# Routed experts in tiles of 64 or 32 rows, ordered by token count, with the shared network cut into 32 units

**Trace summary.** How to read it: one execution, slowest core, us unless ns; L and a number is a source line. 1 busy time by engine, 2 the same in 40 slices (tenths; PEclk the granted TensorE clock), 3 DMA queues, 4 the chain that set the end, 5 groups by cost and what they waited for, 6 DMA issues and landing times.

```text
span 1116.1 us, 13075 instructions
## 1 busy us (share of the span) xinstructions
PE 993.6 (89%) x4992; PEld 466.5 (42%) x4992; DVE 392.2 (35%) x812; ACT 289.8 (26%) x570; POOL 38.4 (3%) x51
## 2 busy tenths in 40 slices
PE   5988689888889997947999999999999999999971
PEld 2434345554644443322444444444444444444420
DVE  1717557777744666772011010111111110111102
ACT  2515335544527666320110110100101001010000
POOL 0000000000000000002000000000000000000003
PEclk9999979999899999988999999999999999999996
DMA  9164844444450002454999999999999999999674
GB/s 350 53 170 157 295 118 121 109 128 136 167 226 1 1 0 88 179 193 180 385 380 380 379 402 380 379 388 381 388 387 382 388 385 375 400 381 389 223 277 155
DMA packets 108421, 286.21 MB, mean 256 GB/s; under 512 B 6368, under 2 KB 10848, under 8 KB 108384
## 3 DMA queue, kind: packets, MB, share of 16 engines
q1 hardware_dynamic: 99072, 270.25, 66.5%
q0 software_dynamic: 2720, 8.92, 2.3%
q10 hardware_dynamic: 6592, 6.56, 1.7%
HBM read 260.27 MB, written 25.43 MB: 256 GB/s over the span
## 4 chain that ended last, share of the span: by engine, by line
PE 70%; DVE 10%; ACT 5%; issue 5%; DMA 5%; SPq 3%; POOL 1%; ACTq 0%; POOLq 0%; DVEq 0%
PE ps L1271 20%; PE ps L1284 10%; PE ps L1293 5%; PE ps L1297 5%; PE ps L1289 5%; PE ps L1033 4%; PE ps L1007 4%; PE ps L990 3%; PE ps L1106 2%; PE ps L1122 2%; DMA kq_parts<-q_lo 1%; PE ps L1093 1%; SPq L287 1%; DMA qst<-kq_parts 1%; PE ps L1204 1%
## 5 line engine op out<-in xcount | busy, mean ns | idle before, releaser
L1271 PE MATMUL ps<-ring,xeT 128*64 128x512 f32 x1088 | 246.6, 601 | 2.3 <-ACT xeT L573 2.3
L952 DVE TENSOR_TENSOR rows<-rows,ps 128x512 f32<-128x512 f32 x32 | 22.0, 687 | 356.3 <-PE ps L1271 356.3
L1271 PEld LDWEIGHTS ps<-ring,xeT 128*64 128x64 f32 x1088 | 76.2, 138 | 149.4 <-issue 144.3
L1284 PE MATMUL ps<-ring,heT 128*64 128x256 f32 x1088 | 124.9, 382 | 1.6 <-DVE heT L974 1.6
L1284 PEld LDWEIGHTS ps<-ring,heT 128*64 128x64 f32 x1088 | 75.1, 137 | 60.7 <-issue 24.3
L559 ACT COPY ye<-ps 128x256 f32<-128x256 f32 x32 | 11.9, 373 | 329.1 <-PE ps L1284 329.1
L1007 PE MATMUL ps<-xT,wp_s 128*128 128x512 f32 x192 | 83.3, 592 | 0.8 <-ACT xT L427 0.8
L466 ACT ACTIVATE pr<-ps,nmx 128x128 f32<-128x128 f32 (+3 forms) x128 | 66.5, 525 | 49.5 <-DVE nmx L742 49.4
L1093 PE MATMUL ps<-kst,qst 128*128 128x128 f32 (+3 forms) x128 | 58.6, 517 | 20.3 <-DMA qst<-kq_parts 16.7
L1289 PE MATMUL ps<-w_shared,tables 128*128 128x512 f32 x128 | 61.3, 623 | 12.0 <-DVE tables L948 12.0
L741 DVE TENSOR_REDUCE mx<-ps 128x2 f32<-128x256 f32 (+3 forms) x64 | 52.6, 822 | 53.3 <-PE ps L1096 53.2
(11 more groups left out here) (186 smaller groups left out, 1030.6 us busy)
## 6 DMA issues: line engine op xcount, KB each, us to landing
ring<-in_rg SPq DMA_DIRECT2D x34, 2048.0 KB, 9.1
ring<-in_ru SPq DMA_DIRECT2D x34, 2048.0 KB, 12.2
ring<-in_rd SPq DMA_DIRECT2D x34, 2048.0 KB, 11.3
kst<-kq_parts SPq DMA_DIRECT2D x32, 256.0 KB, 4.5
qst<-kq_parts SPq DMA_DIRECT2D x32, 256.0 KB, 4.3
xs_sorted<-zero SPq DMA_DIRECT2D x24, 256.0 KB, 4.8
xe<-xs_sorted POOLq DMA_DIRECT2D x18, 256.0 KB, 5.6
ys_sorted<-ye ACTq DMA_DIRECT2D x68, 64.0 KB, 5.7
```

Source lines behind the costliest of these rows:

```text
L1271: last = mm(ps[CAP * half:CAP * half + CAP, bank, :], xeT[:, k, j * CAP:(j + 1) * CAP], w[:, k, half * 512:(half + 1) * 512], start=(k == ...
L1284: last = mm(ps[CAP * half:CAP * half + CAP, 6, 0:256], heT[:, c % 4, (c // 4) * CAP:(c // 4 + 1) * CAP], w[:, c, half * 256:(half + 1) * 2 ...
```

**Starting point.**

- median of three runs: 1120.37 us (1117.36 to 1122.55)
- span of the profiled execution: 1116.1 us
- PE busy: 993.6 us (89%)
- DVE, ACT busy: 392.2 us, 289.8 us
- moved by DMA: 286.21 MB, mean 256 GB/s
- weight loads of the experts: 34 of each part, 2048 KB each
- chain that ended last: PE 70%, DVE 10%, ACT 5%, issue 5%, DMA 5%

**Task.**

```python
b, s, h = hidden_states.shape            # 2 x 512 tokens, H = 512, after a layer norm
x = hidden_states.reshape(-1, h)
shared_out = _swiglu(x, shared_gate_w, shared_up_w, shared_down_w)     # I = 1024
logits = x @ gate_w                                                    # E = 32
topk_ids = jnp.argmax(logits, axis=-1)
topk_val = jnp.max(logits, axis=-1)
scores = jax.nn.sigmoid(topk_val)[:, None]
xs = x * scores
tokens_per_expert = jnp.zeros((E,), jnp.int32).at[topk_ids].add(1)
order = jnp.argsort(topk_ids)
sorted_x = xs[order]
g = _grouped_mm(sorted_x, routed_gate_w, tokens_per_expert)
u = _grouped_mm(sorted_x, routed_up_w, tokens_per_expert)
d = _grouped_mm(jax.nn.silu(g) * u, routed_down_w, tokens_per_expert)
inv = jnp.argsort(order)
return (shared_out + d[inv]).reshape(b, s, h)
```

**Change tried.** The number of tokens of each expert is ranked on the chip. Experts 0 and 1 come first, with 64 rows each, since their weights are asked for before the ranks are known; then come two experts with 128 rows (two tiles), twelve with 64 and sixteen with 32, by falling count, and the weights are asked for in that order. A tile of 32 rows is worked in four column groups of 32, each with a quarter of the output columns. Rows beyond the capacity still go to extra tiles behind the others. The shared network is cut into 32 units of 256 tokens by 128 hidden columns, with the weights as the stationary operand, so that its hidden rows need no transposes; four units run ahead of the first tile and the rest by a fixed list after certain tiles. All weights are laid out so that a partition's part is one run in HBM (16 KB for each part of an expert, where it was rows of 4 or 2 KB). The loops over experts are unrolled.

```diff
-CAP = 64
-XTRA = TOK // CAP - 1
...
+TILE, HALF_TILE = 64, 32
+FIXED, BIG, MID = 2, 2, 12
+CAPS = (TILE,) * FIXED + (2 * TILE,) * BIG + (TILE,) * MID + (HALF_TILE,) * (E - FIXED - BIG - MID)
+ROW = [sum(CAPS[:p]) for p in range(E)]
+MAIN = sum(CAPS)
+GROUPS = MAIN // P
...
+TILES = [(p, min(c, TILE), ROW[p] + o) for p, c in enumerate(CAPS) for o in range(0, c, TILE)]
+LAST = {p: n for n, (p, _, _) in enumerate(TILES)}
...
+        CHUNKS = I // P
+        UNITS_SH = [(quarter, c) for quarter in range(NT // 2) for c in range(CHUNKS)]
+        EARLY = 4
+        PER_TILE = [0] * (FIXED + 2 * BIG) + [0 if j % 3 == 2 else 1 for j in range(MID)] + [2 if j % 4 == 1 else 1 for j in range(16)]
+        FILLED = [EARLY + sum(PER_TILE[:n]) for n in range(len(TILES) + 1)]
+        assert FILLED[-1] == len(UNITS_SH)
+        def fillers(n):
+            return range(FILLED[n], FILLED[n + 1])
...
                 w, view, done = ((rg, w_gate, ld_gate), (ru, w_up, ld_up), (rd, w_down, ld_down))[part]
-                sp.dma_start(view(ring[j]), w[e, :, :].rearrange("a (k p) n -> p (a k) n", p=P)).then_inc(done[j], 16)
+                n = (I, I, D)[part]
+                sp.dma_start(view(ring[j]), w[e, :, :].rearrange("a p (k n) -> p (a k) n", n=n)).then_inc(done[j], 16)
...
-            with sp.Fori(0, E // 2 - 1) as i:
-                for j in range(2):
-                    for part, used in enumerate((ex_g, ex_u, ex_y)):
-                        sp.wait_ge(used, i * 2 + j + 3)
-                        load_expert(bass.ds(i * 2 + j + 2, 1), j, part)
             sp.wait_ge(rt_tab, 1)
+            for p in range(FIXED, E):
+                e = sp.value_load(ovi[0:1, XTRA + 1 + p:XTRA + 2 + p], min_val=0, max_val=E - 1)
+                for part, used in enumerate((ex_g, ex_u, ex_y)):
+                    sp.wait_ge(used, LAST[p - 2] + 1)
+                    load_expert(bass.ds(e, 1), p % 2, part)
...
-            for j in range(2):
-                load_pair(j, slice(j * P, (j + 1) * P))
-            with pool.Fori(0, NT - 1) as i:
-                for j in range(2):
-                    pool.wait_ge(ex_tr, i * 2 + j + 1)
-                    load_pair(j, bass.ds(i * (2 * P) + (j + 2) * P, P))
+            for g in range(GROUPS):
+                if g >= 2:
+                    pool.wait_ge(ex_tr, g - 1)
+                load_group(g, slice(g * P, (g + 1) * P))
...
+            count = ps[:, RANK_BANK, NT * E:NT * E + E]
+            key, place_of, base, over, jump, work, total = (ecnt[:, j, :] for j in range(7))
+            step(nc.vector.scalar_tensor_tensor(out=key, in0=count, scalar=float(E), in1=consts[:, C_KEY:C_KEY + E],
+                                                op0=ALU.mult, op1=ALU.add))
+            step(nc.vector.tensor_tensor(outranks, ecnt[:, 0:1, :].broadcast_to([P, E, E]),
+                                         key.rearrange("p (e o) -> p e o", o=1).broadcast_to([P, E, E]), ALU.is_gt))
+            step(nc.vector.tensor_reduce(place_of, outranks, AX.X, ALU.add))
...
+                if t % 4 == 2:
+                    hidden_shared(t // 4)
...
+            for half in range(2):
+                step(nc.vector.tensor_tensor(perm, ecnt[:, 1:2, :].broadcast_to([P, E // 2, E]),
+                                             iota[:, half * E // 2:(half + 1) * E // 2].rearrange("p (e o) -> p e o", o=1)
+                                             .broadcast_to([P, E // 2, E]), ALU.is_equal))
+                step(nc.vector.tensor_tensor(perm, perm, iota.rearrange("p (o e) -> p o e", o=1).broadcast_to([P, E // 2, E]), ALU.mult))
+                first = XTRA + 1 + half * E // 2
+                step(nc.vector.tensor_reduce(ovs[:, first:first + E // 2], perm, AX.X, ALU.add))
+                hidden_shared(2 + half)
...
-            def tile_up(j, w, bank):
+            def tile_up(size, r, w, bank):
+                width = I * size // P
                 for k in range(KD):
-                    for half in range(2):
-                        last = mm(ps[CAP * half:CAP * half + CAP, bank, :], xeT[:, k, j * CAP:(j + 1) * CAP],
-                                  w[:, k, half * 512:(half + 1) * 512], start=(k == 0), stop=(k == KD - 1))
+                    for g in range(P // size):
+                        last = mm(ps[g * size:(g + 1) * size, bank, 0:width], xeT[:, k, r:r + size],
+                                  w[:, k, g * width:(g + 1) * width], start=(k == 0), stop=(k == KD - 1))
                 return last
...
-            def tile_down(w):
+            def tile_down(size, w):
+                width, blocks = D * size // P, 4 * size // TILE
                 for c in range(I // P):
-                    for half in range(2):
-                        last = mm(ps[CAP * half:CAP * half + CAP, 6, 0:256], heT[:, c % 4, (c // 4) * CAP:(c // 4 + 1) * CAP],
-                                  w[:, c, half * 256:(half + 1) * 256], start=(c == 0), stop=(c == I // P - 1))
+                    part, block = divmod(c, blocks)
+                    for g in range(P // size):
+                        last = mm(ps[g * size:(g + 1) * size, Y_BANK, 0:width], heT[:, block, part * size:(part + 1) * size],
+                                  w[:, c, g * width:(g + 1) * width], start=(c == 0), stop=(c == I // P - 1))
                 return last
...
+            def shared_down(m):
+                quarter, c = UNITS_SH[m]
+                if c == 0 and quarter:
+                    pe.wait_ge(sh_x, 2 * quarter)
+                pe.wait_ge(sh_h, m + 1)
+                for t in range(2):
+                    last = mm(ps[:, t, :], hsT[m % 2][:, t * P:(t + 1) * P], w_down(w_shared)[:, c, :],
+                              start=(c == 0), stop=(c == CHUNKS - 1))
+                last.then_inc(sh_d, 1)
+            def shared(m):
+                quarter, c = UNITS_SH[m]
+                if m:
+                    shared_down(m - 1)
+                tokens = slice(2 * P * quarter, 2 * P * (quarter + 1))
+                for half, w in enumerate((w_gate(w_shared), w_up(w_shared))):
+                    for k in range(KD):
+                        last = mm(ps[:, S_BANK, 256 * half:256 * half + 256], w[:, k, c * P:(c + 1) * P], xT[:, k, tokens],
+                                  start=(k == 0), stop=(k == KD - 1))
+                last.then_inc(sh_up, 1)
+            pe.wait_ge(ld_shared, 48)
+            pe.wait_ge(ln_xT, 3 * NT)
+            for m in range(EARLY):
+                shared(m)
+            rows_transposed(0)
+            gate(0)
+            up(0)
+            for n in range(len(TILES)):
+                if n + 1 < len(TILES):
+                    gate(n + 1)
+                hidden_transposed(n)
+                if n + 1 < len(TILES):
+                    up(n + 1)
+                if opens_group(n + 2):
+                    rows_transposed(TILES[n + 2][2] // P)
+                down(n)
+                for m in fillers(n):
+                    shared(m)
+            shared_down(len(UNITS_SH) - 1)
...
+    def rows_first(w):
+        w = np.asarray(w)
+        w = w.reshape(*w.shape[:-2], w.shape[-2] // P, P, w.shape[-1])
+        return np.swapaxes(w, -3, -2).reshape(*w.shape[:-3], P, -1)
...
+        "rg": rows_first(L0_ffn_routed_gate_w), "ru": rows_first(L0_ffn_routed_up_w), "rd": rows_first(L0_ffn_routed_down_w),
```

More of the change, by code:

```diff
@@ L15 @@
 HB = P // HD
-CAP = 64
-XTRA = TOK // CAP - 1
-SLOTS = (E + XTRA + 1) * CAP
 WORDS = 12288
+TILE, HALF_TILE = 64, 32
[4 more added lines that the diff above has]
+GROUPS = MAIN // P
+XTRA = 16
+SLOTS = -(-(MAIN + (XTRA + 1) * TILE) // P) * P
+TILES = [(p, min(c, TILE), ROW[p] + o) for p, c in enumerate(CAPS) for o in range(0, c, TILE)]
+LAST = {p: n for n, (p, _, _) in enumerate(TILES)}
+STORES = [2 if size == TILE else 4 for _, size, _ in TILES]
+STORED = [16 * sum(STORES[n % 4:n:4]) for n in range(len(TILES))]
+ALL_STORED = [16 * sum(STORES[j::4]) for j in range(4)]
 GU = KD * I
@@ L24 @@
 COLS = 29
-C_IDENT, C_MASK, C_IOTA = 0, 128, 256
-CONSTS = 288
+C_IDENT, C_MASK, C_IOTA, C_KEY = 0, 128, 256, 288
+CONSTS = 320
 MASKED = -1.0e30
@@ L141, in perceiver_layer @@
         heT = place("heT", 32768, [4, P])
-        hsT = place("hsT", 33280, [4, P])
+        ge = place("ge", 33280, [512])
         xe = [place(f"xe{j}", 33792 + 512 * j, [D]) for j in range(2)]
         xeT = place("xeT", 34816, [KD, P])
-        hs = place("hs", 35328, [512])
+        he = place("he", 35328, [512])
         ye = [place(f"ye{j}", 35840 + 256 * j, [256]) for j in range(4)]
-        ge, he, sgt = rows[:, 0, :], rows[:, 1, :], zero[:, :]
+        outranks = place("outranks", 35840, [E, E])
+        hsT = [rows[:, 0, 256 * j:256 * j + 256] for j in range(2)]
+        sgt = zero[:, 0:256]
         fin = [place(f"fin{t}", 8192 + 512 * t, [D]) for t in range(NT)]
@@ L191, in perceiver_layer @@
         sc_done = [sem(f"sc_done{t}") for t in range(NT)]
-        ld_shared, xs_cp = sem("ld_shared"), sem("xs_cp")
```

(206 more changed lines are left out.)

177 lines of the change are left out of this document (45 added, 132 removed).

**After the run.** The kernel now needs 6.7% less time.

The changed kernel takes 1043.20 us (median of five, 1041.53 to 1049.61) where the kernel before takes 1119.41 (1113.11 to 1122.55): a ratio of 0.9335, 95% interval 0.931 to 0.936. The profiled execution is the longest of the five.

A forecast was written before the change was run, and what follows sets the result against it. The loads were to bound the expert stage: start at 522, 4 for the first buffer, 483 of loads, 6 lost at wide experts, 2 for the last product and 22.7 behind give 1040 us profiled, 1044 as median; predicted 1043, between 1024 and 1068.

The forecast's parts named there:

- TensorE sets the end before, the loads lie just behind: Expert stage of the kernel before: TensorE busy 100 of 100 us ends last, loads at 384 GB/s, hardly below 392.
- The two wide experts absorb the extra tiles, worth 34.6 us: Behind the expert loop: the two extra tiles' 34.6 us and two loads go, taken in by the two wider experts.
- that gap at 6 us: Expert loop: 6 us of loading lost while the two wide experts hold their buffers.
- A 32-row tile costs half of a 64-row tile, if four column groups overlap: TensorE in the expert stage: a 64-row tile at most 8.2 + 3.6 us and about 1 of transposes, 32 rows half.
- at most 484: TensorE's work in the changed expert stage: 18 x 12.8 + 16 x 6.4 + 28 x 5.4 us at most.
- The loads set the end afterwards, at 405 GB/s: Changed expert stage: loads of 30 experts and some rows become the limit, 483 us at an estimated 405 GB/s.
- 483 + 6: Changed expert loop: 483 us of loads plus 6 us lost while the wide experts hold their buffers.
- the 392 that the forecast started from: GB/s of a stretch of loads at the start, at which the changed expert stage's loads would last 499 us.
- The stage starts 4 us later, for the ranking: Start of the expert stage: the first tile begins at 522 us, 4 us later because of the ranking.
- the sum: Whole kernel: start, buffer wait, loads, loss at wide experts, last product and end give 1040 us profiled, 1044 as median.
- 2 us behind the last load: End of the expert stage: 2 us for the last product after the loads.
- The slower case, a clock of 0.67: Waits for loads cost TensorE its clock: its work takes some 722 us, the kernel near 1275; chance of slower 0.03.

**Why the prediction was right.**

The main cause of the gain: TensorE's work was cut below the time of the loads and the two extra tiles moved into the loop, so that the loads became the limit, and the longer runs then raised the loads' rate. The expert stage fell from 575.7 to 491.6 us. With the weights laid out as before and all else changed it was 518.3 us; of the 84.1 us the layout is thus worth 26.7, and the rest 57.4. The layout's share comes only with the rest: alone in the kernel before it brought nothing (1117.1 us beside 1117.9). How the 57.4 us divide is not shown: the stage was 53.9 us longer with 64 rows for the small experts and 35.3 longer without the wide ones, and no run puts the old shared network or the looped code back alone.

- **TensorE sets the end before, the loads lie just behind.** Right. With the new layout alone the loads had room (their DMA share fell from 1.02 to 0.97) and the stage kept its 575.7 us.
- **The two wide experts absorb the extra tiles, worth 34.6 us.** Right in kind. The loads went from 34 to 32 of each part. With no wide experts the time was 1068.7 us, 25.5 more than the change's 1043.2. The extra tiles took 43.8 us there, 9.2 more than in the kernel before, 7.5 of it in the first, whose loads were asked for only behind the last main tile; 8.5 came back since the loads had no gap. The forecast put that gap at 6 us.
- **A 32-row tile costs half of a 64-row tile, if four column groups overlap.** Right, but for a little. A gate or up product of 32 rows took 1.93 us, one of 64 rows 3.43 to 3.6, so 0.54 to 0.56 of it, a little more than half. The Trainium skill's page "TensorEngine Tiling (Array Packing)", section "Tiling Modes", lists four tiles of 128 x 32, and says that different tiles can load weights and multiply in parallel; the trace agrees with these 1.93 us. TensorE was busy for 457 of the 491.6 us of the stage, where at most 484 were forecast. With 64 rows for the small experts too the time was 1097.2 us in one run, and TensorE was busy 49 to 50 of 50 us again.
- **The loads set the end afterwards, at 405 GB/s.** The limit was right, the rate mis-sized: 426 GB/s with runs of 16 KB; the 405 was an estimate that no run shows. The 30 loads, gaps included, lasted 477.5 us (535.6 to 1013.1), where 483 + 6 were forecast: 11 too many. Even rows of 4 and 2 KB gave 403 once the loads were the limit; the 392 that the forecast started from was the rate of an early stretch of other loads.
- **The stage starts 4 us later, for the ranking.** Too small. Ranking, bases and slots took 10.6 us of VectorE instead of 4.35, and the four shared units ahead of the first tile, which the sum left out, pushed its start by 3.6 us more: 10 us in all. These units run while TensorE waits for the rows, but their hidden rows wait for VectorE, which works at the slots until 508 us; the rows had landed at 526.0, and TensorE took them up at 530.5. This is read from the trace; a kernel without early units was not tried.
- **2 us behind the last load.** Too small: 10 us passed from the landing of the last load (1013.1) to the last copy (1023.3), since TensorE first worked the tile before and a shared unit of 5.3 us. The end itself took 24.8 us instead of 22.7.
- **The slower case, a clock of 0.67.** It did not come: with TensorE idle 8 of 50 us the granted clock was still 0.97 of 2.4 GHz.

The sum hit closer than its terms deserved. Loads 11 us too long stand against a start 6, a stretch behind the last load 8 and an end 2 us too short. With the 4.1 us of the later counts the profile came to 1048.1 us, 8 more than the 1040 forecast. That the median still met the forecast is luck: the sum added 4 us from profile to median, as in the kernel before, and here the median lay 5 us below the profile.

**What to carry to other kernels.**

When two limits lie 5% apart (here loads at 384 GB/s, held back by TensorE, that could go at 403), lowering the one behind alone is worth nothing, and lowering the one in front alone gains only up to the other: the new layout alone brought 1 us, within the noise, everything else with the old layout 48 us, and both together 76. Rows beyond a fixed capacity are cheap as a second tile of an expert whose weights are already there (8.5 us for two) and dear as a pass behind the loop that loads weights again with nothing beside it (34.6 us in the kernel before, 43.8 where the loads were asked for later). When work becomes cheaper than its loads, look at what is ordered between the last load and the end: it cost 10 us here.

**What the runs showed of the hardware.**

A DMA share near 1 did not show that the loads were the limit. It read 1.02 at 384 GB/s in the kernel before, where TensorE set the pace, 1.04 at 402 where short rows were at their limit, and 1.01 at 427 where long runs were; what told the cases apart was whether TensorE was idle.

Loads of 16 KB runs went 6% faster than rows of 4 and 2 KB (426 against 403 GB/s). The Trainium skill's page "DMA: Bandwidth & Descriptors", section "Specifications", has a fabric ceiling of 435 GB/s. The traces agree: the 426 measured lie just below it. The same section of the Trainium skill's page gives about 358 GB/s as the HBM limit of a core, a stack's 716 divided between two cores; on the one core of this kernel the loads of the loop went at 384 GB/s or more wherever the DMA share was 1 or more, and the measurement decides.
